# A transformer-like block on one core: zeroed rows for the early down products, a whole last tile, and a new order of the work

## The chip, the cores and the metric

The kernel runs on one core of a Trainium2 chip. The metric is the time of one execution in device microseconds; 0.2% of it, some 0.8 us, is about what a measurement of this kernel can tell from no change. The core has five engines with a queue each: TensorE (PE, with its weight loads as PEld), VectorE (DVE), ScalarE (ACT), GpSimd (POOL) and SyncE (SP), which issues the DMAs. They meet only at semaphores, and each takes its instructions in the order in which they are written.

## The reference

2048 tokens of 256 features pass a feed-forward layer, an attention-like layer with a scan over time, a channel mix, and the same feed-forward layer again. In short:

```
def ffn(x):                      # weights are lut[idx], 16 table values
    h = silu(x @ gate.T) * (x @ up.T)       # 256 -> 688
    return h @ down.T                       # 688 -> 256
x = x + 0.5 * ffn(layernorm(x))             # stage 0
y = layernorm(x); u = layer_norm(y, ln1)    # stage 1
k, v, r = mixes of u and u one token earlier, times Wk, Wv, Wr
att = wkv(decay, first, k, v)               # scan over the 2048 tokens
y = y + (sigmoid(r) * att) @ Wo.T
c = layer_norm(y, ln2), mixed with c one token earlier     # stage 2
y = y + sigmoid(c @ Wcr.T) * (square(relu(c @ Wck.T)) @ Wcv.T)
x = x + y
out = x + 0.5 * ffn(layernorm(x))           # stage 3
```

## The kernel before

The tokens stand in eight chunks of 256. The 688 hidden features are five tiles of 128 and a last one of 48 (`ILAST`); `FULL` is 5, so tile number 5 is the short one, and tile number 4 the fifth.

**The opening** builds the feed-forward weights and works on chunks 0 to 3 meanwhile. A weight slice is picked out of the table in four steps: ACT computes eight leaves (`leaves_of`, L744), DVE chooses among them by three bits of the index (`bit`, `take_mask`, `choose`, L1161 to L1175), ACT rounds the result to a high part (`weight_hi`, L734), and DVE takes the rest as a low part (`weight_lo`, L1154). Products in fp32r are made of three passes, high by high, low by high and high by low; PE's `early_gate_up` (L450) is of this kind. The activations z0q are split alike, on ACT (`early_z_hi`) and DVE (`early_z_lo`). Down's slices stay whole in fp32 (`w_dr`) for the opening: `early_down(k, c)` multiplies hidden tile k of chunk c by them in fp32 (L403), over 48 rows for the last tile. `early_silu` and `early_product` (L1206) lie between.

**The A stage** is feed-forward stage 0 for chunks 4 to 7 by tiles of two feature tiles ("A", p), p from 0 to 2: `gate_up` on PE, `silu` on ACT, `product` on DVE (hval), `hidden_hi` on ACT, `hidden_lo` on POOL, and `down` on PE. Attention of the first chunks is already woven in: `time_mix` (the three products for k, v, r), the `wkv_` steps on DVE with their exponentials on ACT, and `att_out`. The statistics of a layer norm are `stats` (bn_stats and bn_aggr) on DVE, `rsqrt` or `rsqrt_double` on POOL and `normalise` on ACT. The bn_aggr of chunk c waits until POOL has read the one before.

**The steady part** is four iterations of `steady(it)`, written out for each engine: attention of chunk b, channel mix of chunk c = b - 1 ("M" tiles: `ck`, `relu`, `relu_square`, `cv`), stage 3 of chunk f = b - 2 ("C" tiles), and the last products of chunk d = b - 3. A written-out **tail** for the last chunks follows. The final piece is `down(1, 7)`: for p = 2 it multiplies the fifth tile in three passes, and then the short tile, whose high and low parts lie in one tile of rows (`hid_tail` by `w_tail`).

Nothing schedules this: the order of calls in the text of each engine is the order in which the engine works.

```
def down(s, c, it):
    for p in range(IP):
        pe.wait_ge(a_hh[s], upto(IP, p, c + 1))
        at = [(k, hid_at("AC"[s], k)) for k in (2 * p, 2 * p + 1) if k < FULL]
        product((p == 0, False), [lo_of("AC"[s], p, c + 1)], tok(down_bank[s], w_down, hid, at))
    mm = whole((False, True), [(down_bank[s][:, t, :], hid_tail["AC"[s]][:, t * P:(t + 1) * P], w_tail[:, i, :])
                               for t in range(TT) for i in range(2)])
```

Of the kernel before, what the change touches and what calls it, by code (L numbers as in the profile page):

```python
# [7 lines left out]
P = 128  # L8
# [3 lines left out]
ALU = mybir.AluOpType  # L12
# [51 lines left out]
def build(nc, x, params, lut, idx_gate, idx_up, idx_down, square, wck, wcv, out):  # L64
    with ExitStack() as ctx:
# [35 lines left out]
        nupw = sb("nupw", [KC])  # L101
        NT = QT // P
# [96 lines left out]
        g_ve, g_pw, g_rs, g_mr = [[sem(f"g_{n}{k}") for k in range(4)] for n in ("ve", "pw", "rs", "mr")]  # L199
        g_y, g_x12 = sem("g_y"), sem("g_x12")  # L200
# [184 lines left out]
        def _(pe):  # L385
# [138 lines left out]
            def down(s, c, it):  # L524
# [6 lines left out]
                for p in range(IP):  # L531
                    pe.wait_ge(a_hh[s], upto(IP, p, c + 1))
# [101 lines left out]
            time_mix(0, 0)  # L634
            gate_up(("A", 1), 1, -2)
            gate_up(("A", 2), 1, -2)
            transposes(0, 2, z03_tok, (v_zl[0], 3))
            time_mix(0, 1)
            time_mix(0, 2)
            down(0, 1, -1)  # L640
            gate_up(("A", 0), 2, -1)
            gate_up(("A", 1), 2, -1)
            transposes(1, 1, z12_tok, (a_xn1, 2))
            gate_up(("A", 2), 2, -1)
            att_out(0)
            transposes(0, 3, z03_tok, (v_zl[0], 4))
            time_mix(1, 0)
            down(0, 2, 0)
            transposes(2, 0, z12_tok, (a_xn2, 1))
            time_mix(1, 1)  # L650
# [8 lines left out]
            ck(0, 0, 1)  # L659
            time_mix(2, 0)  # L660
            ck(0, 1, 1)
            transposes(2, 1, z12_tok, (a_xn2, 2))
            ck(0, 2, 1)
            time_mix(2, 1)
# [9 lines left out]
            cr(1)  # L674
            transposes(3, 0, z03_tok, (v_zl[3], 1))
            ck(1, 3, 2)
            gate_up(("C", 0), 0, 2)
            gate_up(("C", 1), 0, 2)
            transposes(1, 3, z12_tok, (a_xn1, 4))
            gate_up(("C", 2), 0, 2)  # L680
            cv(1, 0)
            att_out(2)
            cv(1, 1)
# [26 lines left out]
            down(1, 5, 8)  # L710
            ck(7, 0, 8)
            ck(7, 1, 8)
            cr(7)
            ck(7, 2, 8)
            ck(7, 3, 8)
            cv(7, 0)
            cv(7, 1)
            transposes(3, 6, z03_tok, (v_zl[3], 7))
            cv(7, 2)
            cv(7, 3)  # L720
            gate_up(("C", 0), 6, 8)
# [10 lines left out]
        def _(act):  # L732
# [157 lines left out]
            def hidden_hi(tile, c, free):  # L890
# [13 lines left out]
            def steady(it):  # L904
# [4 lines left out]
                wkv_exps(b, 0)  # L909
                cmk_hi(c)  # L910
                wkv_exps(b, 1)
                normalise(3, f, z03_tok, xs[:, f], [(p_t[0], min(a, LATE)), (p_t[3], f)])
                relu(c, 0, it)
                sigmoid_exp(b)
                relu(c, 1, it)
                z_hi(3, f, IP * min(a, LATE))
                hidden_hi(("M", 0), c, [(p_dn[0], min(a, LATE)), (p_cv, c)])
                relu(c, 2, it)
                hidden_hi(("M", 1), c, [(p_dn[0], min(a, LATE)), (p_cv, c)])
                tanh(c)  # L920
# [1018 lines left out]
```

## Time and profile before

| | us |
|---|---|
| median of 3 runs | 413.2 (413.1 to 413.87) |
| the profiled execution | 412.37 |
| its span, first to last instruction | 410.6 |
| PE busy | 376.8 (92%) |
| DVE busy | 328.1 (80%) |
| ACT busy | 285.9 (70%) |
| POOL busy | 206.4 (50%) |

The profiled execution is 0.83 us under the median, and 1.8 us of it lie outside the span. Starts are counted from the span's start. A PE record's length includes its way through the array, so successive records overlap; the distance between starts tells the pace. A whole fp32 product of 256 columns leaves two PE records, one fp32r pass leaves one.

### The profile page before, as it was taken

How to read it: one execution, taken by the hardware profiler on the slowest of the kernel's cores; microseconds unless marked ns; L12 is line 12 of the kernel's file. 1: busy time of each engine (PE TensorE's matmuls, PEld its weight loads, DVE VectorE, ACT ScalarE, POOL GpSimd, SP SyncE). 2: the span in 40 equal slices, each digit the busy share in tenths (PEclk: the TensorE clock that was granted, in tenths of full speed). 3: DMA queues.
4: the chain of work that ended last, by engine and by line, in shares of the span. 5: the costliest groups of instructions: out<-in, count | busy, mean ns of one | idle time of the engine just before them, and what ended most of it. 6: DMA issues, size and time to landing. Idle time of an engine off the chain costs nothing. (4 is left out here: it accounts for less than half of the span.)

```text
span 410.6 us, 7550 instructions
## 1 busy us (share of the span) xinstructions
PE 376.8 (92%) x2644; PEld 349.8 (85%) x2644; DVE 328.1 (80%) x586; ACT 285.9 (70%) x514; POOL 206.4 (50%) x284
## 2 busy tenths in 40 slices
PE   0287899998989999999999999999999999999996
PEld 0165788688988989999999999999999999999995
DVE  3999999635789989988989998998998999673422
ACT  5999997945686874874777686586497496536322
POOL 5400000596844563394567649539547555835333
PEclk9999999999999999999999999999999999999999
DMA  7910001120000000000000000000000000000000
GB/s 204 290 47 1 2 0 66 64 77 3 2 0 2 0 2 1 2 2 0 2 26 2 2 26 2 2 26 2 0 15 15 0 2 26 2 2 26 2 27 26
DMA packets 10245, 10.21 MB, mean 25 GB/s; under 512 B 1456, under 2 KB 8800, under 8 KB 10208
## 3 DMA queue, kind: packets, MB, share of 16 engines
q1 hardware_dynamic: 10208, 9.74, 7.5%
q8 instruction: 21, 0.34, 0.3%
q14 instruction: 16, 0.13, 0.1%
HBM read 7.64 MB, written 2.10 MB: 24 GB/s over the span
## 5 line engine op out<-in xcount | busy, mean ns | idle before, releaser
L1768 POOL TENSOR_TENSOR hid_lo<-hval,hid_hi 128x512 fp32r<-128x512 f32 x56 | 75.1, 1347 | 45.6 <-ACT hid_hi L734 45.5
L397 PE MATMUL gu<-z_hi,w_gu_hi 128*128 128x256 f32 (+1 forms) x264 | 68.0, 289 | 2.4 <-issue 1.2
L397 PE MATMUL gu<-z_hi,w_gu_lo 128*128 128x256 f32 (+1 forms) x264 | 65.1, 278 | 0.0
L734 ACT CAST hid_hi<-hval 128x512 fp32r<-128x512 f32 x68 | 41.8, 618 | 30.1 <-DVE hval L1250 21.2
L397 PEld LDWEIGHTS gu<-z_hi,w_gu_hi 128*128 128x128 f32 (+1 forms) x264 | 49.3, 187 | 3.4 <-issue 1.6
L744 ACT ACTIVATE leaf<-bits,lutb,lutd 128x512 f32<-128x512 int32 (+1 forms) x69 | 48.7, 776 | 3.4 <-DVE bits L1161 3.3
L397 PEld LDWEIGHTS gu<-z_hi,w_gu_lo 128*128 128x128 f32 (+1 forms) x264 | 49.3, 187 | 0.3
L397 PE MATMUL gu<-z_lo,w_gu_hi 128*128 128x256 f32 (+1 forms) x264 | 44.2, 278 | 0.1
L397 PEld LDWEIGHTS gu<-z_lo,w_gu_hi 128*128 128x128 f32 (+1 forms) x264 | 36.3, 187 | 0.3 <-DVE z_lo L1154 0.3
L397 PE MATMUL gu<-cmk_hi,w_ck_hi 128*128 128x256 f32 x128 | 35.1, 307 | 0.0
L1260 DVE TENSOR_TENSOR hval<-sil,gu 128x512 f32<-128x512 f32 x32 | 21.6, 678 | 13.9 <-POOL hid_lo L1768 9.9
L397 PE MATMUL gu<-w_down_hi,hid_hi 128*128 128x256 f32 x120 | 31.3, 291 | 1.2 <-DVE hval L1253 1.2
L1775 POOL TENSOR_TENSOR w_down_lo<-w_dr,w_down_hi 128x512 fp32r<-128x512 f32 x2 | 2.5, 1266 | 59.1 <-ACT w_down_hi L734 59.1
L397 PE MATMUL gu<-cmk_hi,w_ck_lo 128*128 128x256 f32 x128 | 31.5, 279 | 0.0
L397 PE MATMUL bankC<-w_cv_hi,hid_hi 128*128 128x256 f32 x128 | 31.4, 280 | 0.0
L397 PE MATMUL bankC<-w_cv_lo,hid_hi 128*128 128x256 f32 x128 | 31.0, 278 | 0.0
L397 PE MATMUL gu<-w_down_lo,hid_hi 128*128 128x256 f32 x120 | 30.2, 282 | 0.0
L888 ACT ACTIVATE sil<-gu 128x512 f32<-128x512 f32 x32 | 18.9, 592 | 14.9 <-PE gu L397 14.7
L880 ACT ACTIVATE sil<-gu 128x512 f32<-128x512 f32 x24 | 14.3, 596 | 18.9 <-PE gu L397 18.7
L1317 DVE RECIPROCAL kv_m<-n 128x256 f32<-128x256 f32 x16 | 27.1, 1727 | 0.1
L1250 DVE TENSOR_TENSOR hval<-sil,gu 128x512 f32<-128x512 f32 x24 | 16.3, 679 | 13.6 <-ACT sil L880 11.4
L1731 POOL TENSOR_TENSOR veps<-mv,eps 128x2 f32<-128x2 f32 x20 | 5.6, 278 | 39.8 <-DVE mv L1236 39.7
(197 smaller groups left out, 1144.6 us busy)
## 6 DMA issues: line engine op xcount, KB each, us to landing
out<-xs SPq DMA_DIRECT2D x8, 256.0 KB, 2.1
w_sq<-in_square SPq DMA_DIRECT2D x5, 256.0 KB, 4.0
xs<-in_x SPq DMA_DIRECT2D x2, 512.0 KB, 4.9
xs<-in_x SPq DMA_DIRECT2D x4, 256.0 KB, 5.4
raw_ck<-in_wck SPq DMA_DIRECT2D x2, 512.0 KB, 4.3
raw_cv<-in_wcv SPq DMA_DIRECT2D x4, 256.0 KB, 3.6
idx_gu<-in_gate SPq DMA_DIRECT2D x5, 128.0 KB, 3.7
idx_gu<-in_up SPq DMA_DIRECT2D x5, 128.0 KB, 4.8
```

The costliest lines, as they stand in the source:

```text
L397: mm = pe.matmul(o, l, m, start=first, stop=last, skip_group_check=True)
L734: return act.copy(dst, src)
L744: ins = act.activation(leaves[n % 2][:, j, 0:cols(n)], bit0[n % 2][:, 0:cols(n)], ACT.Identity, bias=lutb[:, 2 * j:2 * j + 1], scale=lutd[ ...
L880: act.activation(sil[:, SLOTS[i]], flat(gate), ACT.Silu).then_inc(a_sil[s], 1)
L888: act.activation(sil[:, SLOTS[TILES.index(("M", g))]], flat(ck_bank(g)), ACT.Relu).then_inc(a_rl, 1)
L1250: dve.tensor_tensor(h, g, flat(up), ALU.mult).then_inc(v_h[s], 1)
L1260: dve.tensor_tensor(hval[:, q], sil[:, q], flat(ck_bank(g)), ALU.mult).then_inc(v_h2, 1)
L1317: dve.reciprocal(kv_m[:, f], n2[:, f]).then_inc(v_rc, 1)
L1731: pool.tensor_tensor(veps[:, k], mv[:, k, :, 1], eps[:, 0:TT], ALU.add).then_inc(g_ve[k], 1)
L1768: pool.tensor_tensor(hid[1][:, hid_pair(tile)], whole, hid[0][:, hid_pair(tile)].bitcast(F32), ALU.subtract).then_inc(lo_of(stage, p, 1)[0 ...
L1775: pool.tensor_tensor(w_down[1][:, at], w_dr[:, at], w_down[0][:, at].bitcast(F32), ALU.subtract).then_inc(g_dlo, 1)
```

## The change

There are three parts.

1. `w_dr` of the last down slice is written in two instructions, tile 4 by a copy, tile 5 by an activation that scales each row by `rows`, a column of 48 ones and 80 zeros which POOL makes at the start. So `early_down` reads 128 rows for tile 5 also.
2. In the last chunk's `down(1, 7)`, tile 4 is multiplied whole, in fp32, from `hval` and `w_dr`; its high and low parts are no longer made.
3. The order of calls is another in all parts of the program, on PE, ACT, DVE and POOL. Two of the loads of ACT's exponential and silu tables near 74 us (around the early_silu of the last tile) fall away with it.

```diff
+        rows = sb("rows", [1])
...
-                rows = P if k < FULL else ILAST
...
-                      [(acc[c][:, t, :], hid1[0:rows, k % 2, c * CT + t * P:c * CT + (t + 1) * P], w_dr[0:rows, k, :])
+                      [(acc[c][:, t, :], hid1[:, k % 2, c * CT + t * P:c * CT + (t + 1) * P], w_dr[:, k, :])
...
+                    if (s, c, p) == (1, NC - 1, IP - 1):
+
+                        pe.wait_ge(v_h[1], upto(IP, p, c + 1))
+                        q = SLOTS[TILES.index(("C", p))]
+                        whole((False, False), [(down_bank[1][:, t, :], hval[:, q, t * P:(t + 1) * P], w_dr[:, FULL - 1, :])
+                                               for t in range(TT)])
+                        pe.wait_ge(*lo_of("C", p, c + 1))
+                        continue
...
+                if ORDER[n] == ("dn", IP - 1):
+
+                    act.wait_ge(g_rows, 2)
+                    split_hi(w_dr[:, FULL - 1], leaves[n % 2][:, 0, 0:C])
+                    act.activation(w_dr[:, FULL], leaves[n % 2][:, 0, C:], ACT.Identity, scale=rows[:, 0:1]).then_inc(a_whi, 1)
+                    return
...
-                    split_hi(hid[0][:, hid_pair(tile)], values)
+                    if (stage, c) == ("C", NC - 1):
+                        split_hi(hid[0][0:ILAST, hid_pair(tile).start + 1], values[0:ILAST, 1])
+                    else:
+                        split_hi(hid[0][:, hid_pair(tile)], values)
...
+            pool.memset(rows[:], 1.0).then_inc(g_rows, 1)
+            pool.wait_ge(g_rows, 1)
+            pool.affine_select(out=rows[:], in_=rows[:], compare_op=ALU.is_ge, fill=0.0, base=ILAST - 1,
+                               pattern=[[0, 1]], channel_multiplier=-1).then_inc(g_rows, 1)
...
-                    pool.tensor_tensor(hid[1][:, at], whole[:, 0], hid[0][:, at].bitcast(F32), ALU.subtract)
+                    if (stage, c) != ("C", NC - 1):
+                        pool.tensor_tensor(hid[1][:, at], whole[:, 0], hid[0][:, at].bitcast(F32), ALU.subtract)
```

Of the moved calls, these are from DVE's steady iteration and from PE's tail:

```diff
+                stats_x1(b + 1)
                 third(f)
+                third_stats(f)
                 wkv_state(b)
...
             cv(7, 2)
+            gate_up(("C", 0), 6, 8)
             cv(7, 3)
-            gate_up(("C", 0), 6, 8)
```

In the A stage PE's `transposes(0, 2)` and `time_mix(0, 2)` now stand between `down(0, 1)` and the `gate_up` after it, `transposes(0, 3)` behind `time_mix(1, 0)`, and DVE has `stats_x1(2)` between `residual(0)` and `time_dx(0)`, and `stats_x(2)` ahead of `z_low(0, 0)`. In PE's steady iteration `time_mix(b, 1)` stands ahead of `down(1, d)` and `time_mix(b, 2)` ahead of `ck(c, 0)`; on ACT `normalise(3, f)` stands ahead of `cmk_hi(c)`.

ACT in the opening, from the high part of chunk 1's activations on, before (z_tok and hval are the normalised tokens of chunks 2 and 3, w_gu_hi the slices, leaf the leaves; a line number is that of the kernel concerned):

```order
L744 ACTIVATE leaf<-bits,lutb,lutd 128x512 x2
L763 ACTIVATE z_tok<-xs,nbias,rstd 128x256 x2
L763 ACTIVATE hval<-xs,nbias,rstd 128x256 x2
L744 ACTIVATE leaf<-bits,lutb,lutd 128x512 x2
L734 CAST w_gu_hi<-leaf 128x512
L744 ACTIVATE leaf<-bits,lutb,lutd 128x512 x2
L734 CAST z0q_hi<-bankB 128x2x256
L744 ACTIVATE leaf<-bits,lutb,lutd 128x512 x4
L734 CAST z0q_hi<-bankC 128x2x256
L734 CAST w_gu_hi<-leaf 128x512
```

and with the change:

```order
L743 CAST z0q_hi<-bankA 128x2x256
L778 ACTIVATE z_tok<-xs,nbias,rstd 128x256 x2
L778 ACTIVATE hval<-xs,nbias,rstd 128x256 x2
L743 CAST w_gu_hi<-leaf 128x512
L753 ACTIVATE leaf<-bits,lutb,lutd 128x512 x2
L743 CAST z0q_hi<-bankB 128x2x256
L753 ACTIVATE leaf<-bits,lutb,lutd 128x512 x4
L743 CAST z0q_hi<-bankC 128x2x256
L753 ACTIVATE leaf<-bits,lutb,lutd 128x512 x2
```

The first slice's high part now stands ahead of a pair of leaves, and the two leaves that stood between chunk 1 and the tokens have gone to an earlier place.

PE at its very end, before (the last rows of `down(1, 7)`; hid is chunk 7's hidden tile):

```order
L397 MATMUL gu<-w_down_hi,hid_hi 128x256
L397 MATMUL gu<-w_down_lo,hid_hi 128x256
L397 MATMUL gu<-w_down_hi,hid_hi 128x256
L397 MATMUL gu<-w_down_lo,hid_hi 128x256
L397 MATMUL gu<-w_down_hi,hid_lo 128x256 x2
L403 MATMUL gu<-w_tail,hid_lo 128x256 x4
```

and with the change:

```order
L399 MATMUL gu<-w_down_hi,hid_lo 128x256 x4
L405 MATMUL gu<-w_dr,hval 128x256 x2
L405 MATMUL gu<-w_tail,hid_lo 128x256 x4
```

Six passes have become two whole products (the first row of the second piece stands in both kernels), and only the tail still needs POOL.

DVE where a steady iteration begins, before (state and ng are `wkv_state`, th and xs `third`, st and mv the statistics):

```order
L1253 TENSOR_TENSOR hval<-sil,gu 48x256
L1358 SCALAR_TENSOR_TENSOR th<-th,bankC 128x512
L1361 SCALAR_TENSOR_TENSOR xs<-th,xs 128x512
L1271 SCALAR_TENSOR_TENSOR state<-wdec,state,bankA 128x256 x2
L1278 SCALAR_TENSOR_TENSOR ng<-state,wdec,bankA 128x256 x2
L1370 TENSOR_TENSOR dxc<-xn 128x512
L1325 SCALAR_TENSOR_TENSOR cmix<-dxc,par,xn 128x256 x4
L1230 BN_STATS st<-xs 128x6 x2
```

and with the change:

```order
L1271 TENSOR_TENSOR hval<-sil,gu 48x256
L1248 BN_STATS st<-xs 128x6 x2
L1254 BN_AGGR mv<-st 128x2 x2
L1376 SCALAR_TENSOR_TENSOR th<-th,bankC 128x512
L1379 SCALAR_TENSOR_TENSOR xs<-th,xs 128x512
L1248 BN_STATS st<-xs 128x6 x2
L1254 BN_AGGR mv<-st 128x2 x2
L1289 SCALAR_TENSOR_TENSOR state<-wdec,state,bankA 128x256 x2
L1296 SCALAR_TENSOR_TENSOR ng<-state,wdec,bankA 128x256 x2
L1388 TENSOR_TENSOR dxc<-xn 128x512
L1343 SCALAR_TENSOR_TENSOR cmix<-dxc,par,xn 128x256 x4
```

Two sets of statistics now stand ahead of the state scans; one came from the middle of the iteration, one from behind cmix.

## Rows read from the trace of the kernel before

**Rows 1.** Busy time of each engine in a stretch of the steady part.

```profile
core 0: us, PE busy (x) PEld busy (x) DVE busy (x) ACT busy (x) POOL busy (x), PEclk, DMA share, GB/s
220.00:240.00 20.00, 20.00 (x154) 19.29 (x154) 19.27 (x36) 13.92 (x29) 10.99 (x15) 1.00 0.01 1
```

**Rows 2.** PE's timeline, opening: start, us, instruction, in brackets idle before and releaser.

```profile
30.04 1.20 PE L450 MATMUL gu<-z0q_lo,w_gu_hi 128*128 128x512 f32 x4 [1.43 <-DVE z0q_lo L1154]
...
45.27 1.10 PE L403 MATMUL bankT<-w_dr,hid 128*128 128x256 f32 x4 [1.38 <-DVE hid L1206]
```

**Rows 3.** PE's timeline, the A stage.

```profile
119.23 0.36 PE L397 MATMUL gu<-z_hi,w_gu_hi 128*128 128x256 f32 x1 [0.84 <-issue]
...
130.49 1.97 PE L403 MATMUL bankA<-mix,w_sq 128*128 128x256 f32 x8 [0.44 <-DVE y L1384]
...
147.47 0.39 PE L397 MATMUL gu<-z_hi,w_gu_hi 128*128 128x256 f32 x1 [0.45 <-DVE hval L1250]
```

**Rows 4.** Timeline of all engines, the last product.

```profile
403.28 0.42 DVE L1253 TENSOR_TENSOR hval<-sil,gu 48x256 f32<-48x256 f32 x1
...
403.74 0.62 ACT L734 CAST hid_hi<-hval 128x512 fp32r<-128x512 f32 x1 [0.93 <-DVE hval L1253]
...
404.37 0.41 ACT L734 CAST hid_lo<-hval 48x256 fp32r<-48x256 f32 x1
...
404.85 0.37 PE L397 MATMUL gu<-w_down_hi,hid_hi 128*128 128x256 f32 x1
...
405.55 0.72 POOL L1765 TENSOR_TENSOR hid_lo<-hval,hid_hi 48x256 fp32r<-48x256 f32 x1
406.32 0.50 PE L397 MATMUL gu<-w_down_hi,hid_lo 128*128 128x256 f32 x2 [0.76 <-POOL hid_lo L1765]
406.67 0.63 PE L403 MATMUL gu<-w_tail,hid_lo 128*128 128x256 f32 x4
```

**Rows 5.** PE's timeline, early down products: two of tile 2, two pairs of tiles 4 and 5.

```profile
59.90 1.02 PE L403 MATMUL bankT<-w_dr,hid 128*128 128x256 f32 x4
60.76 1.03 PE L403 MATMUL bankA<-w_dr,hid 128*128 128x256 f32 x4
...
75.82 2.19 PE L403 MATMUL bankT<-w_dr,hid 128*128 128x256 f32 x8 [0.51 <-ACT w_dr L734]
77.94 2.19 PE L403 MATMUL bankA<-w_dr,hid 128*128 128x256 f32 x8
```

**Rows 6.** DVE's timeline, the opening.

```profile
29.27 0.71 DVE L1154 TENSOR_TENSOR z0q_lo<-bankC,z0q_hi 128x512 fp32r<-128x512 f32 x1
...
31.74 0.80 DVE L1230 BATCH_NORM_STATS2 st<-xs 128x6 f32<-128x256 f32 x2
...
73.63 0.74 DVE L1175 COPY_PREDICATED leaf<-z_tok,leaf 128x512 f32<-128x512 int32 x1
...
78.98 0.18 DVE L1236 BATCH_NORM_AGGREGATE mv<-st 128x2 f32<-128x6 f32 x1 [2.75 <-POOL nbias L1737]
```

**Rows 7.** ACT's timeline, the last down slice.

```profile
75.17 0.60 ACT L734 COPY w_dr<-leaf 128x512 f32<-128x512 f32 x1
```

**Rows 8.** DVE's timeline, one steady iteration.

```profile
231.63 0.69 DVE L1358 SCALAR_TENSOR_TENSOR th<-th,bankC 128x512 f32<-128x512 f32 x1
...
248.61 0.69 DVE L1260 TENSOR_TENSOR hval<-sil,gu 128x512 f32<-128x512 f32 x1 [1.74 <-POOL hid_lo L1768]
```

**Rows 9.** ACT's timeline, the same iteration.

```profile
238.07 0.62 ACT L734 CAST cmk_hi<-cmix 128x512 fp32r<-128x512 f32 x1 [0.30 <-DVE cmix L1325]
...
241.30 1.08 ACT L812 ACTIVATE z_tok<-xs,nbias,rstd 128x256 f32<-128x256 f32 x2
```

**Rows 10.** PE's timeline, the same iteration: the first pass of ck(c, 0).

```profile
238.98 0.47 PE L397 MATMUL gu<-cmk_hi,w_ck_hi 128*128 128x256 f32 x1
```

**Rows 11.** Timeline of all engines, the tail: chunk 7's tokens for stage 3.

```profile
385.74 1.09 ACT L812 ACTIVATE z_tok<-xs,nbias,rstd 128x256 f32<-128x256 f32 x2 [0.52 <-POOL nbias L1737]
...
389.22 0.60 PE L476 MATMUL bankT<-ident,z_tok 128*128 128x128 f32 x4
```

**Rows 12.** POOL's timeline, the opening.

```profile
12.46 2.35 POOL L1698 TENSOR_TENSOR veps<-mv,eps 128x4 f32<-128x4 f32 x1 [2.22 <-DVE mv L1192]
...
14.76 0.19 POOL L1699 TENSOR_TENSOR nmean<-mv,minus 128x4 f32<-128x4 f32 x1
```

More of the change, by code:

```diff
@@ L659, in _ @@
             ck(0, 0, 1)
+            ck(0, 1, 1)
+            ck(0, 2, 1)
+            transposes(2, 1, z12_tok, (a_xn2, 2))
             time_mix(2, 0)
[L661 to L664, printed above, removed]
             ck(0, 3, 1)
             cv(0, 0)
+            time_mix(2, 1)
             cv(0, 1)
             cv(0, 2)
+            cv(0, 3)
             ck(1, 0, 2)
-            cv(0, 3)
             ck(1, 1, 2)
@@ L1060, in _ @@
             relu(0, 0, 1)
+            normalise(2, 1, z12_tok, x2, [(p_t[1], min(3, NC))])
+            relu(0, 1, 1)
             hidden_hi(("M", 0), 0, [(p_dn[0], 4), (p_cv, 0)])
-            normalise(2, 1, z12_tok, x2, [(p_t[1], min(3, NC))])
+            carry_state(2)
             affine(2, 1, xn2, v_cy2, a_cy2, a_xn2, "ln2_w", "ln2_b", [(v_cm, 2)])
-            relu(0, 1, 1)
+            act.activation(warm[:], mhalf[:, 0:TT], ACT.Exp)
+            hidden_hi(("M", 1), 0, [(p_dn[0], 4), (p_cv, 0)])
@@ L1508, in _ @@
             take_mask(7, 2)
+            take_mask(8, 1)
             choose(7, 2)
[L1510 to L1519 removed]
+            take_mask(8, 0)
+            take_mask(8, 2)
+            early_product(4, 0)
+            weight_lo(7)
+            choose(8, 0)
+            choose(8, 1)
+            early_product(4, 1)
+            choose(8, 2)
+            zero_first()
             early_product(5, 0)
+            stats_x(0)
+            stats_x(1)
             constants()
[L1522 removed]
             early_product(5, 1)
@@ L1530, in _ @@
             product(("A", 0), 0, -3)
+            stats_x1(1)
             product(("A", 1), 0, -3)
@@ L1551, in _ @@
             wkv_new(0)
+            z_low(0, 2)
             wkv_old(0)
@@ L1592, in _ @@
             residual(3)
-            wkv_state(2)
+            stats_x1(3)
             tmix_whole(2, 1)
             channel_dx(1)
+            cmix_whole(1, 0)
             relu_square(0, 1, 1)
-            cmix_whole(1, 0)
+            cmix_whole(1, 1)
             relu_square(0, 2, 1)
-            cmix_whole(1, 1)
+            cmk_lo(1)
+            relu_square(0, 3, 1)
+            wkv_state(2)
             tmix_whole(2, 2)
-            relu_square(0, 3, 1)
-            cmk_lo(1)
+            third(0)
+            third_stats(0)
             wkv_scans(2, 0)
             wkv_scans(2, 1)
-            wkv_new(2)
-            third(0)
-            third_stats(0)
             relu_square(1, 0, 2)
             relu_square(1, 1, 2)
-            stats_x1(3)
-            relu_square(1, 2, 2)
+            wkv_new(2)
+            z_low(3, 0)
             wkv_old(2)
-            z_low(3, 0)
-            relu_square(1, 3, 2)
             wkv_sum(2)
             wkv_sigmoid(2)
+            time_dx(3)
             wkv_reciprocal(2, 0)
-            product(("C", 0), 0, 2)
+            relu_square(1, 2, 2)
+            relu_square(1, 3, 2)
             wkv_reciprocal(2, 1)
-            time_dx(3)
             wkv_ratio(2)
             tmix_whole(3, 0)
+            product(("C", 0), 0, 2)
             tmix_whole(3, 1)
+            product(("C", 1), 0, 2)
             second(2)
             second_stats(2)
-            product(("C", 1), 0, 2)
             tmix_whole(3, 2)
@@ L1893, in _ @@
             hidden_lo(("M", 1), 7)
+            both(7)
             hidden_lo(("M", 2), 7)
```

352 lines of the change are left out of this document (167 added, 185 removed).

## The prediction

> **What bounds the kernel now.** I read the busy time by stretches first. In the steady part PE is busy for all of 20.00 us out of 20 [rows 1], DVE for 19.27, so there the time is the sum of PE's work, and a saving made earlier is carried through to the end unless DVE or ACT cannot follow. Then I read PE's timeline for the places where it is idle, since only these and PE's own work can shrink. The reader is to see three: the opening, where PE stops for a product that DVE has not reached (1.43 and 1.38 us [rows 2]); the A stage, with idle times of 0.84, 0.44 and 0.45, together 1.73 [rows 3]; and the last product, where PE waits 0.76 for POOL, after which nothing is left to hide behind [rows 4]. Everything else that moves is of interest only if it makes a new stop on PE.
>
> The sum is made against the profiled execution, 412.37 us, and applied to the median, 413.2, which is 0.83 higher.
>
> **Early down products over 128 rows.** Groups of four records of tile 2, all over 128 rows, begin 60.76 - 59.90 = 0.86 apart per chunk [rows 5]. Tiles 4 and 5 together begin 77.94 - 75.82 = 2.12 apart per chunk [rows 5], where twice 0.86 is 1.72. The work has as many columns, so the 0.40 must come with the change of shape from 128 to 48 rows and back. Four chunks give 4 x 0.40 = 1.6. PE is the engine that everything waits for here, so it counts in full: **-1.6** (between -1.6 and 0, if the gap has another cause). Rows 49 to 128 of the hidden tile hold older values, which the zeros remove. What it costs: POOL makes `rows` by two small instructions (one small POOL instruction takes 0.19 [rows 12]), long before ACT asks for it, while POOL is idle for its first statistics (2.22 [rows 12]); without that cover it would be 0.4. ACT writes the last slice in two instructions rather than one of 0.60 [rows 7]; I allow 0.7.
>
> **The opening.** The last down slice ends the opening: choose ends at 73.63 + 0.74 = 74.37 [rows 6], but ACT writes it only at 75.17 [rows 7], since a table load and a warm-up stand before it; both are gone. DVE no longer has the statistics of chunk 4 (0.80 and the aggregate [rows 6]) ahead of that choose. So the slice could be there some 0.8 + 0.8 = 1.6 earlier, at about 74.2 with its two instructions. PE must be there too. In the new ACT order the first high part does not wait behind a pair of leaves, nor the high part of chunk 3 behind the second pair; walking the durations through the new order, its low part, which DVE ends at 29.27 + 0.71 [rows 6], is made some 2 us earlier, and the stop of 1.43 goes. `early_product(1, 0)` stands ahead of the masks and the choose of slice 4, and the stop of 1.38 goes. What is late next is slice 4's choose and the silus, at which I find PE gaining and losing again; I get it to `early_down(4, 0)` at 74.5, against 75.82 [rows 5]: **-1.3**. The bounds are 0 (DVE's chain of choices keeps its length) and -2.1 (the 1.6 and PE's stop of 0.51 [rows 5]); I stand nearer to the upper gain because DVE visibly loses work ahead of the last choose.
>
> **The A stage.** The idle time of 0.84 stands at a `gate_up` that follows `down(0, 1)` and waits for the residual; two PE pieces now lie between, so it goes. Against it stand DVE instructions that now wait for POOL in the middle of other work: a bn_aggr cannot start until POOL has read the aggregate before, and such a wait has cost DVE 2.75 [rows 6]. `stats_x1(2)` now has such a wait ahead of `time_dx(0)` and of the scans, behind which the residual of chunk 5 stands; and `transposes(0, 3)` no longer fills the stop ahead of `time_mix(1, 0)` (0.44 [rows 3]). The bounds are -1.73, all idle time gone, and +2.75, one such wait passed on whole. I take **0**: the gains and the new stops that I find when walking through it are about equal.
>
> **The steady part.** PE has no stop here to lose. What can go wrong is `cmk_hi(c)`, priced with the rivals. In the new order DVE begins with `stats_x1(b + 1)`, which needs nothing of this iteration, where before `third` had to wait for PE's last cv; and DVE had 1.74 idle in the middle [rows 8], where these statistics stood just ahead. So DVE can begin earlier by about what is now put in front. I take **0**.
>
> **The tail.** PE's `gate_up` of chunk 6 now goes ahead of `cv(7, 3)`: 24 passes at 20.00 / 154 = 0.13 [rows 1] are 3.1 us by which chunk 7's statistics start later. Its tokens were ready at 385.74 + 1.09 = 386.83, and PE took them at 389.22 [rows 11]: slack 2.4, so PE stops 0.7. It stops while ACT, DVE and POOL make chunk 6's last hidden tile, for which the next down has to wait anyway (chunk 7's wait of that kind is 0.76 [rows 4]); I count **+0.2**, between 0 and 0.7.
>
> **The last product.** Before, PE waits for a chain: hval ends at 403.28 + 0.42, ACT's two casts, POOL's two subtractions, PE at 406.32, end at 406.67 + 0.63 = 407.30 [rows 4]. Now PE reaches the fifth tile at 404.85 and needs only hval, there since 403.70. Two whole products take what four records took above, 0.86 [rows 5], to 405.71. ACT's casts are both over 48 rows, 0.41 each [rows 4]: 404.56; POOL's one subtraction of 0.72: 405.3, so it is hidden, where it was the bound. The tail products end at 405.71 + 0.63 = 406.34: **-0.96**, between -0.5 (the whole products at half as much again) and -1.1 (as quick as six passes at 0.12). By the measured pace a whole product takes 0.43, three reduced passes 3 x 0.12. The Trainium skill's page "FP8 and Floating Point Precision", section "TensorE Precision Notes", counts a true FP32 product as four passes and so speaks against multiplying whole; four passes at 0.12 would give 0.48 each, the end 0.1 later and this term -0.86. The trace has two records per product, 0.43 in all, and decides. The end moves because the wait is shorter, though PE works 0.1 longer.
>
> **Sum:** -1.6 - 1.3 + 0 + 0 + 0.2 - 0.96 = -3.6. The profiled execution would become 408.8, the median 413.2 - 3.6 = **409.6**.
>
> **Rivals.** (a) More: the A stage loses all its 1.73 and the opening reaches its bound, 0.8 further: 409.6 - 2.5 = 407.1. For it: PE takes whatever it is given. Against: the waits that I find.
> (b) The 48 rows are not why the pairs are slower, so the change does not do what its name says: 409.6 + 1.6 = 411.2. Against it: nothing else distinguishes these records.
> (c) `cmk_hi` comes late. If DVE does not begin earlier, two sets of statistics put `wkv_state` and cmix about 2.0 later (0.80 and an aggregate each [rows 6]), and ACT's normalise puts 1.0 more ahead of it (1.08 [rows 9]), while PE arrives 1.7 later, by one `time_mix`; the margin was 238.98 - 238.07 - 0.62 = 0.3 [rows 9, 10]. That leaves a stop of 1.0 in each of four iterations: 409.6 + 4.0 = 413.6, as before. At half the size, 411.6. For it: `third` started right at PE's beat, at 231.63 [rows 8]. Against it: DVE's 1.74 idle [rows 8].
> (d) **Slower:** DVE stands behind POOL. Three statistics are moved up, each ahead of work that PE needs (the last early product, the low part of chunk 4, the residual of chunk 5); each can hold DVE for 2.75 [rows 6], together 8.25. If two of three reach PE, 5.5: 409.6 + 5.5 = 415.1. It decides from the point at which more than 3.6 of the 8.25 reach PE. Against it: for the first two PE has other products to do meanwhile. How long POOL takes is not its own matter: a small POOL instruction that takes 0.19 took 2.35 beside DVE's long copies [rows 12]. The Trainium skill's page "SBUF — State Buffer", section "Who interferes with whom", has the rule: an operation of DVE with two inputs from SBUF locks POOL's reads out for its whole length; the trace agrees by the 2.35, and by that rule POOL's answers come later the busier DVE is, which makes (d) likelier.
>
> **Chances.** Forecast 0.58 (its own range 408 to 411), (a) 0.15, (b) 0.07, (c) 0.12, half of it at half size, (d) 0.08. Faster by over 0.2% (0.8 us, about what a measurement can tell from no change): 0.58 + 0.15 + 0.07 + 0.06, say 0.85; slower 0.08; the same 0.07. The range leaves out (d), the full size of (c) and the far side of (a): 406.8 to 412.6.
>
> **What would show it.** Right: the pairs of tiles 4 and 5 begin 1.73 apart in each chunk; the first of them before 75 us; PE busy 20.00 in stretches of the steady part; no POOL wait of PE in the last product, its end 1.5 us after the start of the whole products. Wrong: PE stops at `gu<-cmk_hi` in each iteration (c); idle times on DVE ended by POOL's nbias or shift, with PE stops behind them (d); pairs still 2.12 apart (b).

## The result and the profile after

The changed kernel is **slower**: median 415.7 us (413.75 to 417.82, 17 runs) beside 413.47 (412.11 to 414.18) for the kernel before on the same chip, a ratio of 1.0054 with the 95% interval 1.0038 to 1.0071, or 2.2 us. The forecast was 409.6 with a range to 412.6; it was wrong, in sign too. Its sign and size are those of rival (d), but, as the runs show, (d)'s mechanism was named only in part.

| | before | after |
|---|---|---|
| profiled execution | 412.37 | 416.53 |
| its span | 410.6 | 414.8 |
| PE busy | 376.8 | 380.3 |
| DVE busy | 328.1 | 327.1 |
| ACT busy | 285.9 | 282.9 |
| POOL busy | 206.4 | 199.5 |

What was forecast for PE's own work came true. Early down products and the last product, from PE's timeline of the changed kernel (start, length, instruction, in brackets idle before and releaser):

```profile
75.60 1.96 PE L405 MATMUL bankT<-w_dr,hid 128*128 128x256 f32 x8
77.40 1.89 PE L405 MATMUL bankA<-w_dr,hid 128*128 128x256 f32 x8
79.13 1.03 PE L405 MATMUL bankB<-w_dr,hid 128*128 128x256 f32 x4
83.28 1.10 PE L405 MATMUL bankB<-w_dr,hid 128*128 128x256 f32 x4 [3.13 <-DVE hid L1224]
84.22 3.39 PE L405 MATMUL bankC<-w_dr,hid 128*128 128x256 f32 x8
87.40 0.83 PE L477 MATMUL bankT<-ident,z_tok 128*128 128x128 f32 x4
...
409.99 1.03 PE L405 MATMUL gu<-w_dr,hval 128*128 128x256 f32 x4
410.67 0.82 PE L405 MATMUL gu<-w_tail,hid_lo 128*128 128x256 f32 x4
```

Two pairs begin 1.80 and 1.73 apart, against 2.12 in [rows 5]; the last product ends 410.67 + 0.82 - 409.99 = 1.50 after the start of the whole products, and no POOL wait of 0.76 is left [rows 4]. But in the middle of the third pair PE stands 3.13 us, which it did not before, for `early_product(5, 1)` on DVE (L1224). DVE's timeline around that product, in the changed kernel:

```profile
75.33 0.74 DVE L1248 BATCH_NORM_STATS2 st<-xs 128x6 f32<-128x256 f32 x2
...
77.90 0.25 DVE L1254 BATCH_NORM_AGGREGATE mv<-st 128x2 f32<-128x6 f32 x2 [0.63 <-POOL nbias L1759]
78.07 0.95 DVE L1232 TENSOR_SCALAR wdec<-wdec 128x2 f32<-128x2 f32 x1
79.06 2.26 DVE L1234 TENSOR_TENSOR upw<-wdec,par 128x2 f32<-128x2 f32 x1
81.35 1.20 DVE L1236 TENSOR_SCALAR nupw<-upw 128x2 f32<-128x2 f32 x1
82.46 0.68 DVE L1224 TENSOR_TENSOR hid<-sil,gu 48x512 f32<-48x512 f32 x1
...
83.77 0.68 DVE L1228 SCALAR_TENSOR_TENSOR xs<-bankA,xs 128x512 f32<-128x512 f32 x1
...
85.03 0.74 DVE L1248 BATCH_NORM_STATS2 st<-xs 128x6 f32<-128x256 f32 x2
```

The wait for POOL in the statistics, rival (d)'s mechanism, is only 0.63. What takes long are L1232 to L1236: `constants()`, three instructions over two columns, which prepare the decay of the scans and are wanted only far later. In the kernel before, where they stood ahead of `stats_x(1)`, DVE's timeline has them at a tenth:

```profile
75.01 0.16 DVE L1214 TENSOR_SCALAR wdec<-wdec 128x2 f32<-128x2 f32 x1
75.20 0.16 DVE L1216 TENSOR_TENSOR upw<-wdec,par 128x2 f32<-128x2 f32 x1
75.40 0.17 DVE L1218 TENSOR_SCALAR nupw<-upw 128x2 f32<-128x2 f32 x1
```

POOL's timeline in the changed kernel shows why:

```profile
77.73 1.27 POOL L1798 TENSOR_TENSOR w_down_lo<-w_dr,w_down_hi 128x512 fp32r<-128x512 f32 x1
78.96 2.34 POOL L1728 TENSOR_TENSOR w_ck_lo<-raw_ck,w_ck_hi 128x1024 fp32r<-128x1024 f32 x1
81.26 1.26 POOL L1798 TENSOR_TENSOR w_down_lo<-w_dr,w_down_hi 128x512 fp32r<-128x512 f32 x1
...
83.71 2.35 POOL L1728 TENSOR_TENSOR w_ck_lo<-raw_ck,w_ck_hi 128x1024 fp32r<-128x1024 f32 x1
```

Each of the three ends with one of POOL's subtractions: 78.07 + 0.95 = 79.02 beside 77.73 + 1.27 = 79.00, then 81.32 beside 81.30, then 82.55 beside 82.52. Each constant waits for the one ahead of it, and in the gap POOL begins the next subtraction. The residual at 83.77, which reads a PSUM bank and one tile of SBUF, takes its usual 0.68 beside a subtraction, and so do the statistics at 85.03, which read one tile of SBUF, with their usual 0.74. The Trainium skill's page "SBUF — State Buffer", section "Who interferes with whom", states the rule in full: VectorE and GpSimd share a pair of SBUF ports, which an instruction of VectorE contends for when it has two SBUF inputs or, as a `tensor_scalar` can, runs in a two-port mode, and whichever engine issues first keeps the pair for the whole instruction. The trace agrees by the 2.26 of the instruction with two inputs; whether the two `tensor_scalar` of 0.95 and 1.20 ran in a two-port mode, no run shows. The prediction used one half of this rule, DVE holding up POOL; here POOL holds up DVE. So these two engines do not meet only at semaphores.

The trace of the kernel before has the same case, unused by the prediction: one instruction of DVE takes 0.71, and 1.67 where POOL was half a us ahead of it. POOL's and DVE's timelines before:

```profile
119.89 1.62 POOL L1801 TENSOR_TENSOR kv_m<-kv_m,ex 128x512 f32<-128x512 f32 x1
120.39 1.67 DVE L1307 TENSOR_TENSOR ng<-ng,n 128x512 f32<-128x512 f32 x1
...
217.35 0.71 DVE L1307 TENSOR_TENSOR ng<-ng,n 128x512 f32<-128x512 f32 x1
```

The stop costs more than its length. From busy times by stretches of the changed kernel (after the engines' columns the granted clock of PE, the DMA share and GB/s):

```profile
core 0: us, PE busy (x) PEld busy (x) DVE busy (x) ACT busy (x) POOL busy (x), PEclk, DMA share, GB/s
...
83.00:84.00 1.00, 0.72 (x3) 0.68 (x4) 0.97 (x3) 0.00 (x0) 0.92 (x3) 1.00 0.00 0
...
85.00:86.00 1.00, 1.00 (x4) 0.81 (x3) 0.91 (x5) 0.00 (x0) 1.00 (x1) 0.50 0.00 0
...
88.00:89.00 1.00, 0.32 (x4) 0.10 (x1) 0.11 (x1) 0.73 (x2) 0.00 (x0) 1.00 0.04 14
```

PE resumes at 83.28 at full clock (2.4 GHz), is at half (1.2 GHz) in the stretch from 85 to 86, and back at full from 88. In between a pair takes 87.40 - 84.22 = 3.18 instead of 1.73. So the next piece, the transposes, begin at 87.40 where the kernel before began them at 84.29: 3.1 later, though the pairs had gained.

In the A stage PE has three stops where [rows 3] has 0.84, 0.44 and 0.45:

```profile
122.53 0.36 PE L399 MATMUL gu<-z_hi,w_gu_hi 128*128 128x256 f32 x1 [0.90 <-DVE xs L1243]
...
134.12 1.97 PE L405 MATMUL bankA<-mix,w_sq 128*128 128x256 f32 x8 [0.88 <-DVE y L1402]
...
145.41 0.65 PE L477 MATMUL bankT<-ident,z_tok 128*128 128x128 f32 x4 [0.96 <-ACT z_tok L827]
```

In the steady part PE is as full as in [rows 1], so rival (c) did not happen:

```profile
220.00:240.00 20.00, 20.00 (x151) 19.30 (x150) 18.21 (x37) 13.55 (x26) 12.56 (x18) 1.00 0.01 2
```

### The profile page after: what moved, and what is told of

It is laid out like the page before. It is cut to its first block and busy times, and to the rows that moved or that the text cites. A ratio compares the mean times of both kernels' runs of the same rounds, so it can differ in the third digit from the quotient of the medians.

```text
span 414.8 us, 7549 instructions
## 1 busy us (share of the span) xinstructions
PE 380.3 (92%) x2642; PEld 354.8 (86%) x2642; DVE 327.1 (79%) x586; ACT 282.9 (68%) x513; POOL 199.5 (48%) x285
## 5 line engine op out<-in xcount | busy, mean ns | idle before, releaser
L1791 POOL TENSOR_TENSOR hid_lo<-hval,hid_hi 128x512 fp32r<-128x512 f32 x56 | 72.6, 1303 | 62.7 <-ACT hid_hi L743 62.7
L399 PE MATMUL gu<-z_hi,w_gu_hi 128*128 128x256 f32 (+1 forms) x264 | 69.0, 291 | 2.0 <-DVE xs L1243 0.9
L399 PE MATMUL gu<-z_hi,w_gu_lo 128*128 128x256 f32 (+1 forms) x264 | 66.3, 281 | 0.0
L399 PE MATMUL gu<-z_lo,w_gu_hi 128*128 128x256 f32 (+1 forms) x264 | 45.4, 282 | 0.0
L1753 POOL TENSOR_TENSOR veps<-mv,eps 128x2 f32<-128x2 f32 x20 | 4.4, 218 | 83.3 <-DVE mv L1254 83.3
L1822 POOL TENSOR_TENSOR kv_m<-ex,state 128x512 f32<-128x512 f32 x8 | 9.9, 1243 | 40.1 <-ACT ex L866 24.8
```

Source lines behind the costliest of these rows:

```text
L399: mm = pe.matmul(o, l, m, start=first, stop=last, skip_group_check=True)
L1753: pool.tensor_tensor(veps[:, k], mv[:, k, :, 1], eps[:, 0:TT], ALU.add).then_inc(g_ve[k], 1)
L1791: pool.tensor_tensor(hid[1][:, hid_pair(tile)], whole, hid[0][:, hid_pair(tile)].bitcast(F32), ALU.subtract).then_inc(lo_of(stage, p, 1)[0 ...
L1822: pool.tensor_tensor(kv_m[:], ex[:, 2], state[:, 2, :, 0:CT], ALU.mult).then_inc(g_d1, 1)
```

## The experiments

All are compared with the kernel before on the same chip; its medians there were 412.59 (e1 to e4), 412.91 (e5 to e8), 412.53 (e9 to e12), 412.93 (e13 to e16) and 412.29 (e17, e18).

| run | median, us | ratio to before (95%) |
|---|---|---|
| e1_constants_first | 410.65 | 0.9956 (0.9940 to 0.9972) |
| e2_before_constants_late | 423.14 | 1.0256 (1.0234 to 1.0278) |
| e3_parts_only | 411.68 | 0.9981 (0.9969 to 0.9993) |
| e4_first_product | 411.12 | 0.9968 (0.9956 to 0.9980) |
| e5_new_opening_only | 410.53 | 0.9942 (0.9925 to 0.9958) |
| e6_a_stage | 411.27 | 0.9962 (0.9948 to 0.9975) |
| e7_pool_later | 412.06 | 0.9983 (0.9969 to 0.9996) |
| e8_rows_only | 412.56 | 0.9991 (0.9982 to 1.0000) |
| e9_pad_only | 414.09 | 1.0034 (1.0022 to 1.0045) |
| e10_rows_64_bytes | 410.56 | 0.9939 (0.9921 to 0.9957) |
| e11_normalise_first | 409.95 | 0.9930 (0.9913 to 0.9946) |
| e12_best | 410.84 | 0.9948 (0.9931 to 0.9965) |
| e13_rows_last | 408.72 | 0.9898 (0.9881 to 0.9915) |
| e14_rows_128_bytes | 409.91 | 0.9929 (0.9913 to 0.9944) |
| e15_after_rows_last | 413.98 | 1.0022 (1.0008 to 1.0036) |
| e16_two_lines | 409.05 | 0.9906 (0.9890 to 0.9923) |
| e17_parts_rows_last | 410.01 | 0.9939 (0.9925 to 0.9953) |
| e18_pad_128_bytes | 413.40 | 1.0024 (1.0014 to 1.0035) |

### The blocked constants: e1, e2, e7

e1, in the changed kernel, on DVE:

```diff
             early_product(5, 0)
+            constants()
             stats_x(0)
             stats_x(1)
-            constants()
             early_product(5, 1)
```

> The changed kernel with one line moved: constants() on DVE ahead of stats_x(0), instead of behind stats_x(1). Theory P (shared port): its three instructions over 128x2 took 0.95, 2.26 and 1.20 us because POOL's long subtractions ran meanwhile; moved to where POOL does nothing they take 0.16 each, early_product(5, 1) is done by 79.5, and PE's stop of 3.13 goes together with the 3.2 us at half clock behind it, about 1.65: 4.8 off, near 410.9. Theory S (rival d as the prediction put it, statistics waiting for POOL): the wait in stats_x(1) stays ahead of the product, only the constants' undisturbed 0.5 is won: near 415.2. Theory O (the opening's stop of 2.80 is the loss): no change, 415.7.

The ratio falls from 1.0054 to 0.9956, 4.05 us. The three instructions take 0.16, 0.16 and 0.17, as in the kernel before, the wait in the statistics is still 0.63, and PE's stop is gone. In its place one of rival (d)'s other waits shows: `stats_x(2)`, ahead of `z_low(0, 0)`, stands 1.97 for POOL, and the first `gate_up` of the A stage, which needs that low part, takes 8.39 instead of 7.95 in the changed kernel.

e2 is the reverse, in the kernel before: `constants()` behind `stats_x(1)`.

> The kernel before with one line moved: constants() on DVE behind stats_x(1) instead of ahead of it, nothing else. Theory P: the three instructions then run beside POOL's w_down_lo and w_ck_lo and take 4 to 5 us together instead of 0.5; early_product(5, 1) ends near 85 where PE wants it at 81.0, so PE stops about 4 and loses up to 1.6 to the clock: 413.5 + 4 to 6, near 418.5. Theory S: only 0.5 of undisturbed work is put ahead of the product, which ends at 80.7 instead of 80.2, still before 81.0: 413.5.

It is slower by 2.56%, 10.6 us for one moved line, about twice what theory P expected. DVE's timeline, then PE's clock by stretches, both of e2:

```profile
79.66 0.95 DVE L1214 TENSOR_SCALAR wdec<-wdec 128x2 f32<-128x2 f32 x1
80.64 2.30 DVE L1216 TENSOR_TENSOR upw<-wdec,par 128x2 f32<-128x2 f32 x1
82.97 2.27 DVE L1218 TENSOR_SCALAR nupw<-upw 128x2 f32<-128x2 f32 x1
```

```profile
84.00:88.00 4.00, 2.02 (x5) 1.21 (x5) 3.12 (x4) 0.00 (x0) 3.74 (x7) 0.50 0.00 0
88.00:92.00 4.00, 4.00 (x10) 2.33 (x9) 0.69 (x1) 0.00 (x0) 0.00 (x0) 0.50 0.00 0
92.00:96.00 4.00, 3.33 (x15) 2.92 (x15) 2.17 (x6) 1.51 (x3) 1.30 (x1) 0.50 0.59 192
```

The stop was 4.30, near the 4 expected, but the clock stayed at half for over 12 us, not 3; by busy times in stretches of 1 us it was back at full at 97.3. PE worked for some 10.6 us of that time, which costs about 5.3 (an estimate from these rows): with the stop 9.6 of the 10.6.

e7 leaves DVE as it is in the changed kernel and moves POOL:

```diff
             rsqrt(0, 0)
+            rsqrt(0, 1)
             down_lo(0)
             split_raws(0, 1)
             down_lo(1)
-            rsqrt(0, 1)
```

> The changed kernel with nothing moved on DVE; on POOL rsqrt(0, 1) goes ahead of down_lo(0), split_raws(0, 1) and down_lo(1), so that POOL waits for the aggregate of stats_x(1) and then runs small instructions while DVE does constants(). Theory P (the constants are blocked by POOL's long subtractions): they take 1.5 together or less instead of 4.4, early_product(5, 1) comes by 80.3, and nearly all of e1's gain is there: 410.7 to 411.7. Theory L (what counts is the place of constants() in DVE's list, whatever POOL does): no change, 415.7.

DVE's timeline of e7, with the constants at the same place of its list as in the changed kernel:

```profile
76.88 0.14 DVE L1232 TENSOR_SCALAR wdec<-wdec 128x2 f32<-128x2 f32 x1
77.05 0.16 DVE L1234 TENSOR_TENSOR upw<-wdec,par 128x2 f32<-128x2 f32 x1
77.24 0.17 DVE L1236 TENSOR_SCALAR nupw<-upw 128x2 f32<-128x2 f32 x1
```

Theory P holds: with POOL idle they are short at this place too. The gain, 1.0054 to 0.9983, is 2.9 us, less than e1's. Its executions lie further apart and fall in two groups by their mean granted clock: the five with 0.996 or 1.000 took 410.9 to 411.85, near e1, the seven with 0.992 took 411.9 to 413.06. The trace is of one of the five; where the seven lost their clock it does not show.

### The parts alone: e3, e8, e17

e3 is the kernel before, order and all, with the diff's two parts; e8 has the zero rows and the products over 128 rows alone.

> The kernel before in its own order, with the two parts alone: down's last slice written with zero rows and multiplied over 128 rows, and the last chunk's fifth tile multiplied whole. By the terms of the prediction: 1.5 (pairs 1.73 apart instead of 2.12; a little of the 1.6 is lost where the third pair comes to the last early product) and 0.96: near 411.0. If the parts gain nothing and the order makes all of the difference: 413.5.

> The kernel before in its own order with the zero rows and the down products over 128 rows alone. By the trace of e3: pairs 1.73 apart, less 0.24 for the last slice that ACT writes later in two instructions: about 1.1 off, and e3 takes 0.7 more by the whole fifth tile. So about 0.7 above e3's 411.7: 412.4 where the kernel before has 413.1. If the 128 rows gain nothing: as the kernel before.

e3 won 0.8 us where 2.5 was expected, and e8 0.4 (0 to 0.7). Yet in e3's trace the last product is as short as forecast, and the pairs begin 1.83, 1.73 and 1.88 apart, together 7.16 instead of 8.47. What was longer is the first `gate_up` of the A stage, which the parts do not touch: 7.9 us instead of 7.6, and so in the changed kernel and in e5 and e8, which all have the tile `rows`. That led to the next group.

### Where a tile lies: e9, e10, e13 to e16, e18

`rows` is one element wide, but its allocation takes 32 bytes per row and stands ahead of `xs`, `z`, `hid`, `cmix`, `cmk` and others, all of which move by 32 bytes. e9 is the kernel before with that alone:

```diff
         nupw = sb("nupw", [KC])
+        unused = sb("unused", [1])
```

> The kernel before with one line added: an SBUF tile of one element, which nothing reads or writes, where the changed kernel has its rows tile. It takes 32 bytes, so every tile behind it (xs, z, hid, cmix, cmk, mix) moves from a multiple of 64 bytes to 32 beyond one, as in the changed kernel; the order and the instructions are those of before. Theory A (the addresses slow PE's reads): the first gate_up of the A stage, 66 records, takes 7.85 us instead of 7.6, an iteration of the steady part 33.1 instead of 32.9, together about 1.0 more than the kernel before: 412.9 + 1.0 = 413.9. Theory N (these differences come from the other edits or from the chip): 412.9 and 7.6.

Slower by 0.34%, 1.4 us. From PE's timelines, the first pass of that `gate_up` and the transposes behind it, in the kernel before, in e9, and in e13 below:

```profile
85.62 0.39 PE L397 MATMUL gu<-z_hi,w_gu_hi 128*128 128x256 f32 x1 [0.67 <-ACT z_hi L734]
...
93.25 0.60 PE L476 MATMUL bankT<-ident,z_tok 128*128 128x128 f32 x4
```

```profile
85.69 0.39 PE L398 MATMUL gu<-z_hi,w_gu_hi 128*128 128x256 f32 x1 [0.68 <-ACT z_hi L735]
...
93.63 0.60 PE L477 MATMUL bankT<-ident,z_tok 128*128 128x128 f32 x4
```

```profile
82.68 0.38 PE L399 MATMUL gu<-z_hi,w_gu_hi 128*128 128x256 f32 x1 [0.68 <-ACT z_hi L743]
...
90.36 0.60 PE L477 MATMUL bankT<-ident,z_tok 128*128 128x128 f32 x4
```

From start to start the same 66 passes take 7.63, 7.94 and 7.68 (to the end of the last record, as some expectations count, 0.2 more), at a granted clock of 1.00 in all three. e10 and e14 are e5 (below) with the tile 64 and 128 bytes wide:

> e5 with the rows tile allocated as 16 elements, 64 bytes, of which only the first is used: all tiles behind it lie at multiples of 64 bytes again. Theory A: the first gate_up of the A stage takes 7.6 us again, and e5's 410.5 falls by about 1.0 to 409.5. Theory N: 410.5.

> e5 with the rows tile allocated as 32 elements, 128 bytes: the tiles behind it move by 128 bytes. If the effect repeats every 128 bytes: 409.1 and gate_ups of 7.8, as e13. If any move costs (the distance to the weights, which do not move): 410.5 and 8.1, as e5 and e10.

64 bytes win nothing (the first `gate_up` again takes 7.94). 128 bytes bring it to 7.68, but the ratio only from 0.9942 to 0.9929, with overlapping intervals; a wait that takes some of it back is told at e18. e13 puts the tile behind all others:

```diff
-        rows = sb("rows", [1])
...
         hid = [sb(f"hid{s}", [HID, CT], F32R) for s in ("_hi", "_lo")]
+        rows = sb("rows", [1])
```

> e5 with the rows tile allocated behind all others, so that every other tile has the address it has in the kernel before. Theory A (what slows PE is where the tiles behind rows lie): the first gate_up of the A stage takes 7.8 us with its last record instead of 8.1, and the 1.4 that the unused tile cost in e9 comes back: 410.5 - 1.4 = 409.1. Theory N (e9's loss is another matter): 410.5 and 8.1.

From 0.9942 to 0.9898, 1.8 us: theory A. e13 is the fastest of all, 1.02% ahead of the kernel before. e15 and e16 do the same in the changed kernel and in e1:

> The changed kernel with nothing but its rows tile allocated behind all others. Theory A: 1.4 less than the changed kernel's 415.7, 414.3, with PE's stop of 3.1 ahead of early_down(5, 2) still there. Theory N: 415.7.

> e1 with the rows tile behind all others: the changed kernel with two lines moved, constants() and the allocation. If the blocked constants (e1, e7) and the moved tiles (e9) are all that separates the changed kernel from the forecast, 410.65 - 1.4 = 409.2, beside the forecast of 409.6. If the tiles play no part: 410.65.

Both came within 0.4 of what was expected. e16, the changed kernel with two lines moved, takes 409.05, 3.9 less than the kernel before. e17 does it for the parts alone, and e18 tries 128 bytes where nothing else differs:

> e3 (the kernel before in its own order, with the zero rows, the products over 128 rows and the whole fifth tile) with the rows tile behind all others. Its parts by the traces: pairs 8.47 to 7.16 and the slice 0.24 later, 1.07 off; the last product 0.99 off; together 2.1. So 412.9 - 2.1 = 410.8, and 1.2 to 1.4 less than e3 against the same kernel before. If e3 had lost for another reason than the tiles: 0.9 off, as e3.

> e9 with its unused tile of 128 bytes instead of 32. If the effect repeats every 128 bytes: as the kernel before, 412.9, with its first gate_up in 7.8 us. If any move of the tiles costs: 414.3 and 8.1, as e9.

e17 wins 0.61%, 2.5 us (1.9 to 3.1). That holds both the prediction's two terms, 1.6 + 0.96, and the 2.1 that the traces add up to. e18 is a miss for both readings of it, 1.0 slower. Its trace has the four iterations of the steady part in 132.29 us, like the kernel before with 132.33 (e9: 132.68), so PE's pace is back; the loss is a single wait of PE in the tail, for `ng`. DVE, POOL and PE there, first in the kernel before, then in e18:

```profile
346.41 0.69 DVE L1313 SCALAR_TENSOR_TENSOR n<-er,kv_m 128x512 f32<-128x512 f32 x1
...
346.44 1.82 POOL L1768 TENSOR_TENSOR hid_lo<-hval,hid_hi 128x512 fp32r<-128x512 f32 x1 [0.62 <-ACT hid_hi L734]
...
352.66 1.99 PE L403 MATMUL bankA<-w_sq,ng 128*128 128x256 f32 x8 [0.16 <-DVE ng L1321]
```

```profile
346.52 1.73 DVE L1314 SCALAR_TENSOR_TENSOR n<-er,kv_m 128x512 f32<-128x512 f32 x1
...
346.41 1.30 POOL L1769 TENSOR_TENSOR hid_lo<-hval,hid_hi 128x512 fp32r<-128x512 f32 x1 [0.47 <-ACT hid_hi L735]
...
353.81 1.99 PE L404 MATMUL bankA<-w_sq,ng 128*128 128x256 f32 x8 [1.07 <-DVE ng L1322]
```

It fits the lock again: DVE was ahead by 0.03 in the kernel before, POOL by 0.11 in e18, and there DVE lost 1.0. e14 has the same wait of PE (1.01 for ng). Why POOL came first in both kernels with 128 bytes was not tried. So in these traces the effect of the place repeats after 128 bytes, as far as PE's pace goes; other widths than 32, 64 and 128 were not tried.

### The order: e4, e5, e6, e11, e12

e5 has the changed order in the opening alone, with the constants first; e1 has it everywhere.

> The kernel before in its own order from the A stage on, with the two parts and with the changed kernel's order of the opening alone (on DVE with constants() ahead of stats_x(0), as in e1). It takes e1 apart: if the changed order of the A stage costs about 1.2 (stops of 0.90, 0.88 and 0.96 in e1 where the kernel before had 0.84, 0.44 and 0.45), this is faster than e1 by 0.5 to 1.2: 409.5 to 410.2. If the new orders behind the opening cost nothing: e1's 410.7. If the new opening gains nothing over the old one: e3's 411.7.

0.9942 against e1's 0.9956, with overlapping intervals; from the first `gate_up` of the A stage to that of chunk 7 e5 takes 309.85 and e1 310.74. e13 and e16, the same pair with the tile behind, take 308.70 and 309.09. So the order behind the opening costs 0.4 to 0.9 in these four traces; the ratios, 0.9898 and 0.9906 for the second pair, cannot tell it from nothing.

e4, e11 and e12 tried to shorten the opening: e4 and e12 by `early_product(0, 0)` ahead of `bit(4)` and `choose(2, 1)` on DVE, e11 (on e10) by the start of ACT's list as in the kernel before.

> e1 with, besides, early_product(0, 0) on DVE ahead of bit(4) and choose(2, 1): the product ends 1.4 earlier, PE's stop of 2.80 at 33.37 shrinks to about 1.4. Theory O: that stop and the half clock behind it reach the end, so 1.4 to 3 below e1. Theory P: slice 8's choose on DVE sets when the opening ends (74.66), DVE's work ahead of it is the same, so e1's time within 0.5.

> e10 with ACT's start as in the kernel before: early_normalise(0) ahead of the third pair of leaves and both early_z_hi ahead of the last pair. DVE waited 2.16 for the first z0q_hi in e5 (0.16 in the kernel before). Theory I (this idle time is what the new order of the opening lost): about 1.4 of it goes, DVE's chain of choices and with it early_down(4, 0) come 1.4 earlier than in e10, and the time falls by 0.8 to 1.4. Theory W (the third pair of leaves is then late for choose(1, 0), and DVE waits there instead): as e10.

> e11 with early_product(0, 0) on DVE ahead of bit(4) and choose(2, 1), as in e4. In e4 PE's stop of 2.8 became stops of 1.46 and 2.13 and nothing was won, since the last choose set the end. If DVE's chain in e11 is 1.4 shorter, PE's own work may bind, and up to 1 more is won; if DVE's chain still binds: as e11 within 0.4.

None moved the first pair: it began at 74.96 in e1, 75.06 in e10 and 75.10 in e11, and e12's last choose came 0.7 later than e11's. In e11 DVE's idle time for the first z0q_hi fell to 0.98, and waits for ACT's leaves of 0.46 and 0.93 came in its place: theory W in the trace, while the medians, 0.6 apart, leave it open. In the changed kernel ACT is busy for 19.97 us of the stretch from 20 to 40 and DVE for 19.44, so there a wait that is taken away comes back elsewhere. PE's stop there (2.80 at 33.37) was not removed but split in e4 (1.46 and 2.13), so what it is worth by itself stays open.

e6 shortens PE's three stops in the A stage of e1 by moving `transposes(0, 3)`, `normalise(1, 2)`, `residual(1)` and `wkv_scans(1, 1)` forward.

> e1 with four moves in the A stage: PE transposes(0, 3) ahead of time_mix(1, 0); ACT normalise(1, 2) ahead of affine(2, 0); DVE residual(1) between the two halves of wkv_scans(0), and wkv_scans(1, 1) ahead of channel_dx(0). PE's three stops there (0.90, 0.88, 0.96) should shrink by 0.8, 0.4 and 0.8, together 2.0, which the steady part, where PE has no stop, carries to the end: 410.7 - 2.0 = 408.7. If DVE, which is busy for 27 of 30 us there, only hands the wait to a later place: 410.7.

A miss: nothing won. The stops became 0.78, 0.44 and 1.31, now for z_lo, y and xn, and one of 0.35 came up behind them. The waits were handed on.

## Why the prediction was wrong, by its own steps

- **128 rows, -1.6: right.** The spacing fell to 1.73, and e16's four pairs take 82.08 - 75.14 = 6.94 instead of 84.29 - 75.82 = 8.47 [rows 5], 1.53 less. In the kernel before's own order 1.31 of it came (e3). The two writes of the last slice took 0.82 rather than 0.7.
- **"What it costs", nothing: the first step that failed.** I priced the instructions that make `rows`, not its allocation. With the tiles behind it moved by 32 bytes PE's passes in the first `gate_up` took 4% longer, and the whole kernel 1.4 us in e9, 1.3 between the changed kernel and e15.
- **The opening, -1.3: right.** e13 differs from e17 by the order of the opening alone and is 0.41% ahead, 1.7 us; its first pair begins at 74.45 instead of 76.08. In the changed kernel it began at 75.60 because its opening started later: the first load of indexes, for which DVE's `bits` waits, landed late in that execution (`bits` at 5.85, in e1 and e16, which begin alike, at 4.48 and 5.57). DVE's timelines of the kernel before, the changed kernel and e7, which has the changed order up to the first pair:

```profile
4.47 0.43 DVE L1166 TENSOR_SCALAR bits<-idx_gu 128x512 int32<-128x512 int32 x1 [1.98 <-DMA idx_gu<-in_up]
...
5.85 0.43 DVE L1184 TENSOR_SCALAR bits<-idx_gu 128x512 int32<-128x512 int32 x1 [3.29 <-DMA idx_gu<-in_up]
...
4.55 0.43 DVE L1184 TENSOR_SCALAR bits<-idx_gu 128x512 int32<-128x512 int32 x1 [1.80 <-DMA idx_gu<-in_up]
```

  In e7 the first pair began at 74.42, 1.40 ahead of the kernel before, and both reasons hold: the last choose ended at 73.47 instead of 74.37, and ACT wrote the slice at once (73.51) instead of 0.80 later. DVE's longer wait for the first z0q_hi (1.92 in the changed kernel, before 0.16) did not undo this. It is one execution each, and e1, also early (4.48), has its first pair only at 74.96, with PE at half clock in the opening for some 7 us instead of some 3.
- **What is behind the last choose: the second step that failed, and the larger.** I followed the order up to `early_down(4, 0)` and took it that the pairs then run through. `constants()`, which the diff moves behind `stats_x(1)`, I did not list. It cost 4.41 instead of 0.49 on DVE, and 4.05 (e1) to 4.8 (e15 to e16) at the end.
- **The A stage, 0:** a loss of 0.4 to 0.9 in the traces for all behind the opening, within the bounds. About 0.5 of it in e16 is the first `gate_up`, 8.17 instead of 7.68 in e13, behind (d)'s wait of `stats_x(2)`. **The steady part, 0: right**; (c)'s wait for cmk_hi is nowhere. **The tail, +0.2:** no wait of PE shows at `transposes(3, 7)` in the changed kernel; in e15 and e16, where PE's passes are faster, it is 0.33, within the bounds.
- **The last product, -0.96: right.** From the end of the last `gate_up` to the end it takes 411.49 - 407.31 = 4.18 instead of 407.30 - 402.13 = 5.17, 0.99 less.
- **Rival (d)** has the right sign and size, and the right pair of engines. Its mechanism is only half of it: its three waits for statistics were 0.63, none (2.00 in e16) and 2.27 in the changed kernel, and the last, ahead of `time_dx(0)`, left PE's stop for the residual at 0.90 where it was 0.84. So its point of decision was not how it came; a lock of ports was, of which it did not speak in this direction.

The sum with the two missing terms: -3.6 + 4.4 (the middle of 4.05 and 4.8) + 1.4 = +2.2, which is what was measured. (The prediction's own terms add up to -3.66, which it wrote as -3.6.) Without the two the forecast stands: 409.05 in e16 beside 409.6, a gain of 3.9 beside 3.6. That it comes so near is partly luck: the opening gave some 0.4 more than its term, and the order behind it cost 0.4 to 0.9 where nothing was counted.

## What to carry to other kernels

When a change moves an instruction of VectorE of the kind that was held here (a `tensor_tensor` with both inputs in SBUF, or a `tensor_scalar`; bn_stats was not held), look at what GpSimd runs at the new place: the price is the rest of GpSimd's instruction, not its own length. At its old place the instruction looks short; that such instructions are held can be read from others in the same trace (0.71 and 1.67 above). Allocate a new small tile behind the others, so that none of them moves, and read the pace of untouched matmuls after any change of the layout. A stop of TensorE of some 3 us is to be priced with the half clock behind it.

## What was not expected of the hardware

- 32 unused bytes in front of the operands cost 1.4 us of 413 (e9) at an unchanged granted clock; 64 bytes (e10) win nothing back, 128 (e18) give PE's pace back. What in the chip does this no run here shows.
- Three instructions of 0.16 us became 4.4 to 5.5 (0.95 + 2.30 + 2.27 in e2), and leads of 0.03 and 0.11 us decided whether POOL or DVE paid (e18).
- The clock: the three executions of the changed kernel with a mean granted clock of 0.987 or 0.988 took 416.8 to 417.8 us, the three with 0.992 415.9 to 416.5, the eleven with 0.995 or 0.996 413.8 to 415.9. How long PE stays at half clock after a stop, some 3 us after 3.13 and over 12 about 4.30 (the last 2 of the stop among them), could not have been read from the trace of before.
